# Ternary weights by ScalarE's sign and one VectorE min, and four heads written back a slab later

## The edit

The GpSimd compare is gone. ScalarE makes sign(w + thr) into the same small buffer, and VectorE makes min(w > thr, sign) from it, instead of (w > thr) - (w < -thr). GpSimd keeps only its DMA queue, in which the casts of V weights 1 and 2 now come right after the constants. ScalarE no longer empties the eight transposes of the first slab's quantised x; VectorE does, between quantisation and threshold, and TensorE's matmul for alpha comes after the sixth transpose instead of the second. Of the heads, 3, 7, 11 and 15 alone are now stored in the second slab; the other twelve are stored in the first.

```diff
+    def late(h):
+        return 1 if h % 4 == 3 else 0
     def is_cast(n):
         (kind, g), b = units[n]
-        return kind in PLAIN and (g == 0 or (kind == "H" and g == 1 and b % 2 == 1))
+        return kind in PLAIN and (g == 0 or (kind == "H" and g == late(b) == 1))
     def is_kept(n):
...
         if kind == "H":
-            return g == b % 2
+            return g == late(b)
...
 # GpSimd
-            e.wait_ge(*VD.of("thr"))
-            for u in range(4):
-                for q in range(4):
-                    i = 4 * u + q
-                    if i >= 2:
-                        e.wait_ge(*VD.of("tern", (i - 2) // 4, (i - 2) % 4))
-                    e.tensor_scalar(ostb[:, (q % 2) * 2048:(q % 2 + 1) * 2048],
-                                    fw32[u][:, q * 2048:(q + 1) * 2048], thrN[:], None, ALU.is_lt
-                                    ).then_inc(*PD.up(u, q))
-                    if u >= 2 and q == 1:
-                        cast(aside[u - 2])
+            cast(aside[0])
+            cast(aside[1])
             cast(unit_of[("V", 0), 0])
             cast(aside[2])
...
-            cast(unit_of[("H", 1), 1])
-            for g in range(2, NSL):
-                e.wait_ge(*VD.of("ev", ("P5", g - 2), 15))
-                load_x(g)
+            for g in range(2, NSL + 1):
+                if g < NSL:
+                    e.wait_ge(*VD.of("ev", ("P5", g - 2), 15))
+                    load_x(g)
                 if g == 2:
-                    for h in range(3, H, 2):
-                        cast(unit_of[("H", 1), h])
+                    for h in range(H):
+                        if late(h):
+                            cast(unit_of[("H", 1), h])
...
 # TensorE
-                if i == 1:
+                if i == 5:
                     e.wait_ge(*VD.of("acc1"))
                     e.matmul(pA[:, 0:1], onesf[:], acc1[:], start=True, stop=True).then_inc(*TD.up("alpha"))
...
 # VectorE
-                e.wait_ge(*PD.of(u, q))
+                e.wait_ge(*SD.of("sign", u, q))
...
                 e.scalar_tensor_tensor(ring[u % 3][:, cs], fw32[u][:, cs], thrP[:], tmp,
-                                       ALU.is_gt, ALU.subtract).then_inc(*VD.up("tern", u, q))
+                                       ALU.is_gt, ALU.min).then_inc(*VD.up("tern", u, q))
...
             quantise("A", 0, range(TPS))
-            e.wait_ge(*SD.of("abs", 15))
-            e.tensor_reduce(acc1[:], accw[:], AX.X, ALU.add).then_inc(*VD.up("acc1"))
+            for i in range(8):
+                if i == 6:
+                    e.wait_ge(*SD.of("abs", 15))
+                    e.tensor_reduce(acc1[:], accw[:], AX.X, ALU.add).then_inc(*VD.up("acc1"))
+                e.wait_ge(*TD.of("turn", "A", 0, i))
+                e.tensor_scalar(xTof(0)[:, i * 1024:(i + 1) * 1024], pT[i % 2][:].bitcast(F16), -MAGIC, None,
+                                ALU.add).then_inc(*VD.up("pT", i))
+                VD.note("xT", "A", 0, i)
             e.wait_ge(*TD.of("alpha"))
...
 # ScalarE
-            for i in range(8):
-                turned("A", 0, i)
+            def sign(u, q):
+                i = 4 * u + q
+                if i >= 2:
+                    e.wait_ge(*VD.of("tern", (i - 2) // 4, (i - 2) % 4))
+                e.activation(ostb[:, (i % 2) * 2048:(i % 2 + 1) * 2048], fw32[u][:, q * 2048:(q + 1) * 2048],
+                             ACTF.Sign, bias=thrP[:]).then_inc(*SD.up("sign", u, q))
+
+            e.wait_ge(*VD.of("thr"))
+            for u in range(4):
+                for q in range(4):
+                    sign(u, q)
```

More of the change, by code:

```diff
@@ L118, in kept_at @@
         if kind == "H":
-            return unit_of[("H", b % 2), b]
+            return unit_of[("H", late(b)), b]
         return unit_of[(kind if kind in PLAIN else "P1", 0), b]
@@ L197, in emit @@
         thrP = sb("thrP", 1, F32, 4)
-        thrN = sb("thrN", 1, F32, 4)
         KINDS = "ALYC"
@@ L236, in emit @@
         TD, VD, SD = count("TD"), count("VD"), count("SD")
-        PD = count("PD")
         CL = count("consts_in")
@@ L386, in _ @@
                 cast(unit_of[("P4", 0), b])
-            cast(unit_of[("H", 1), 1])
-            for g in range(2, NSL):
-                e.wait_ge(*VD.of("ev", ("P5", g - 2), 15))
-                load_x(g)
+            for g in range(2, NSL + 1):
+                if g < NSL:
+                    e.wait_ge(*VD.of("ev", ("P5", g - 2), 15))
+                    load_x(g)
                 if g == 2:
-                    for h in range(3, H, 2):
-                        cast(unit_of[("H", 1), h])
-            if NSL == 2:
-                for h in range(3, H, 2):
-                    cast(unit_of[("H", 1), h])
+                    for h in range(H):
+                        if late(h):
+                            cast(unit_of[("H", 1), h])
         @blk.tensor
@@ L409, in turn @@
                 if ti >= 2:
-                    e.wait_ge(*SD.of("pT", ti - 2))
+                    e.wait_ge(*(VD if ti < 10 else SD).of("pT", ti - 2))
                 for j in range(2):
@@ L431, in block @@
                     if k == 0 and ic % 2 == 0:
-                        e.wait_ge(*SD.of("xT", kind, g, ic // 2))
+                        e.wait_ge(*(VD if phase == ("P1", 0) else SD).of("xT", kind, g, ic // 2))
                     return e.matmul(bank(phase, k)[:], xt[:, ic * SLAB + t * 128:ic * SLAB + (t + 1) * 128],
@@ L464, in post @@
                 e.wait_ge(*VD.of("kd", g, h))
-                if ti >= 2:
-                    e.wait_ge(*SD.of("pT", ti - 2))
+                e.wait_ge(*SD.of("pT", ti - 2))
                 for t in range(TPS):
@@ L806, in _ @@
             e.wait_ge(*VD.own())
-            e.tensor_scalar(thrN[:], alph[:], -0.5, None, ALU.mult).then_inc(*VD.up())
             e.tensor_scalar(thrP[:], alph[:], 0.5, None, ALU.mult).then_inc(*VD.up("thr"))
@@ L862, in _ @@
         def _(e):
-            ti = 0
+            ti = 8
             def rstd(kind, g):
```

## The computation

```python
def ffn(x, weight):                       # used twice, with the same weight
    alpha = maximum(mean(abs(weight)), EPS)
    w_q = clip(round(weight / alpha), -1, 1)           # ternary
    beta = maximum(max(abs(x), -1, keepdims=True) / 127, EPS)
    x_q = clip(round(x / beta), -127, 127)
    return (x_q @ w_q.T) * alpha * beta

def attn(x):                              # 16 heads of 128
    q, k, v = x @ Wq.T, x @ Wk.T, x @ Wv.T             # q times K ** -0.5
    g = log_sigmoid(x @ Wg.T)
    # per token: S = S * exp(g) + k v ;  y = q S
    return layernorm(y, gamma, beta) @ Wo.T

x = x + 0.5 * ffn(layernorm(x), weight)
x = x + attn(layernorm(x))
x = x + 0.5 * ffn(layernorm(x), weight)
```

## Baseline

| | |
|---|---|
| median of 3 runs | 3595.8 us (3594.79 to 3596.15) |
| profiled execution, its own time | 3595.74 us |
| its span (slowest core) | 3594.2 us; other cores 3582.4 to 3593.7 us |
| mean granted TensorE clock | 0.982 to 0.985 |
| busy share PE, DVE, ACT, POOL | 95%, 56%, 24%, 4% |
| chain that ended last | PE 81%, DMA 8%, DVE 6% |
| cast loads of heads (ring<-wh) | 24 of 1.5 MB, median 17.9 us to landing |
| stores of heads (s_h<-ring) | 16 of 1.5 MB, median 16.4 us to landing |
| loads of ffn weights (fw<-fw) | 16 of 1 MB, median 37.0 us to landing |

### Profiler output for the unedited kernel

How to read it: one execution, slowest core, us unless ns; L and a number is a source line. 1 busy time by engine, 2 the same in 40 slices (tenths; PEclk the granted TensorE clock), 3 DMA queues, 4 the chain that set the end, 5 groups by cost and what they waited for, 6 DMA issues and landing times.

```text
span 3594.2 us, 51939 instructions; the slowest of 8 cores (3582.4 to 3594.2 us)
## 1 busy us (share of the span) xinstructions
PE 3409.6 (95%) x19426; PEld 1687.2 (47%) x19426; DVE 2011.4 (56%) x3716; ACT 874.1 (24%) x1441; POOL 128.4 (4%) x90
## 2 busy tenths in 40 slices
PE   1699999989999999999999999999999999999988
PEld 0244554445544454445544455444554445444543
DVE  4817763277633866158661776428662486614663
ACT  4022322123221232213311232212322133212320
POOL 2800000000000000000000000000000000000000
PEclk9799999999999999999999999999999999999989
DMA  7599977687336443463334533364334634344323
GB/s 213 126 226 187 210 174 226 183 195 208 141 141 205 141 147 141 155 189 132 144 147 175 174 132 141 148 197 146 141 141 147 202 132 153 141 164 158 139 102 117
DMA packets 66115, 582.40 MB, mean 162 GB/s; under 512 B 7392, under 2 KB 7424, under 8 KB 27984
## 3 DMA queue, kind: packets, MB, share of 16 engines
q1 hardware_dynamic: 56448, 507.54, 39.6%
q0 software_dynamic: 9424, 71.55, 12.6%
HBM read 566.48 MB, written 83.89 MB: 181 GB/s over the span
## 4 chain that ended last, share of the span: by engine, by line
PE 81%; DMA 8%; DVE 6%; another core or an unknown queue 2%; issue 1%; SPq 1%; ACT 1%; POOL 1%; DVEq 0%; ACTq 0%; POOLq 0%
PE pj L433 45%; PE pj L519 29%; PE pT L415 3%; DMA ring<-wh 3%; DVE ring L657 1%; DMA first<-wv 1%; DMA s_h<-ring 1%; DMA fw<-fw 1%; SPq L307 1%; DMA ring<-wo 1%; PE pP L493 1%; PE pY L503 1%; DMA ring<-s_h 1%; PE pT L468 1%
## 5 line engine op out<-in xcount | busy, mean ns | idle before, releaser
L433 PE MATMUL pj<-ring,xT 128*128 128x512 bf16 x8000 | 1779.1, 381 | 38.0 <-DVE ring L657 31.3
L519 PE MATMUL pj<-xT,ring 128*128 128x512 bf16 x6144 | 1369.4, 380 | 26.9 <-DMA ring<-s_h 12.1
L433 PEld LDWEIGHTS pj<-ring,xT 128*128 128x128 bf16 x8000 | 776.2, 98 | 946.5 <-issue 63.6
L519 PEld LDWEIGHTS pj<-xT,ring 128*128 128x128 bf16 x6144 | 590.5, 98 | 710.1 <-issue 39.4
L856 DVE SCALAR_TENSOR_TENSOR ost<-pj,coC,res 128x512 f32<-128x512 f32 x128 | 96.1, 751 | 719.8 <-PE pj L433 707.1
L909 ACT ACTIVATE lsg<-pj 128x512 f32<-128x512 f32 x128 | 76.4, 597 | 808.3 <-PE pj L519 757.2
L671 DVE TENSOR_TENSOR_SCAN Cs<-rest_s,lsg 128x512 f32<-128x512 bf16 x128 | 156.1, 1219 | 168.2 <-ACT lsg L912 168.2
L665 DVE SCALAR_TENSOR_TENSOR res<-pj,coA,res 128x512 bf16<-128x512 f32 x128 | 95.8, 748 | 179.2 <-PE pj L433 176.5
L914 ACT ACTIVATE E<-Dl 128x512 bf16<-128x512 f32 x128 | 80.6, 630 | 393.8 <-DVE sm L680 391.3
L665 DVE SCALAR_TENSOR_TENSOR res<-pj,res 128x512 bf16<-128x512 f32 x128 | 88.3, 690 | 121.8 <-PE pj L433 121.8
L415 PE MATMUL pT<-idenh_s,nb 128*128 128x128 f16 x1024 | 77.7, 225 | 78.9 <-DVE nb L621 75.0
(11 more groups left out here) (111 smaller groups left out, 2498.9 us busy)
## 6 DMA issues: line engine op xcount, KB each, us to landing
ring<-s_h SPq DMA_DIRECT2D x104, 1536.0 KB, 6.8
ring<-s_f SPq DMA_DIRECT2D x60, 2048.0 KB, 7.9
ring<-s_v SPq DMA_DIRECT2D x28, 2048.0 KB, 7.8
ring<-s_o SPq DMA_DIRECT2D x28, 2048.0 KB, 7.8
ring<-wh POOLq DMA_DIRECT2D x24, 1536.0 KB, 17.9
out<-ost SPq DMA_DIRECT2D x128, 256.0 KB, 4.1
s_h<-ring SPq DMA_DIRECT2D x16, 1536.0 KB, 16.4
fw<-fw SPq DMA_DIRECT2D x16, 1024.0 KB, 37.0
```

The costliest lines, as they stand in the source:

```text
L433: return e.matmul(bank(phase, k)[:], xt[:, ic * SLAB + t * 128:ic * SLAB + (t + 1) * 128], buf(n)[:, ic * 512:(ic + 1) * 512], start=ic == ...
L519: mm = e.matmul(bank(phase, 3 * h + j)[:], buf(n)[:, ic * 384 + j * 128:ic * 384 + (j + 1) * 128], xt[:, ic * SLAB:(ic + 1) * SLAB], start ...
```

## Measured

New time over old: 0.9905, so faster.

The changed kernel takes 3561.8 us (median of 4 runs, 3560.95 to 3565.09) against 3596.0 us before: a ratio of 0.9905, 95% interval [0.9888, 0.9922], 34 us less.

The account below looks back on a forecast made before the run. TensorE was taken as starved up to about 460 us and as the bound from there; 30 to 36 us won less 7 to 17, about 20, plus some 5 in slab two gave 3572 us, 8 in 10 between 3550 and 3588.

Parts of the forecast that it names:

- the start of the program: First slab up to the V weights: the DMA engines start on these about 30 us earlier; 30 to 36 us won.
- The working up to V: Ternary weights, first slab: first unit ends near 87 instead of 106 us, last quarter near 135 instead of 175 us.
- the first unit: First quarters of the ternary weights: compare 7.41 us, VectorE step 5.7 us each; ends near 87 instead of 106 us.
- the shortened period: Ternary steps after the first unit: each loses 2.3 us of a period of 6.0, so twelve lose 27 us.
- the 135 stated: End of the last quarter of the ternary weights: near 135 us instead of 175 us.
- That the DMA engines pass an earlier start on: First slab: DMA engines, nearly idle from 75 to 125 us, start on the V weights about 30 us earlier.
- The four added stores: First slab, twelve heads stored instead of eight: one or two longer turns per ring buffer, 7 to 17 us given back.
- its strongest case for a slower kernel: First slab: four added stores, 6 MB, stretch sixteen heads by 40 us or more, about 3605 us; slower given 0.04.
- some 5 us: Second slab: four casts fewer and four direct loads more win some 5 us.
- The sum of the prediction: Whole kernel: 30 to 36 us won less 7 to 17, about 20, and some 5 us in the second slab; 3572 us.

## Looking back

### Why the prediction was right, and where it was off

The prediction was 3572 us, between 3550 and 3588, with the start of the program as the gain; the measured 3561.8 us lies inside, 10 us below.

**The main cause, as predicted.** The change is faster because GpSimd no longer computes while VectorE makes the ternary weights. The ternary part alone, with the heads written back as before, has a ratio of 0.9908 [0.9884, 0.9931]; the whole change has 0.9905. The V matmuls of the first slab start 34.6 us earlier, where 30 to 36 were forecast. Of the sixteen VectorE steps ten fell from 4.64 us and three of the first five from 5.73 us to 2.34 us, the duration that the last step of the kernel before showed once GpSimd had finished. Putting a compare whose result nobody reads back beside twelve of the sixteen steps made these 3.9 to 5.8 us long, most of them 4.34, started V 22.3 us later and cost 24 to 26 us in all. So 22 of the 34.6 us are shown to be GpSimd's running beside VectorE. The other 12 are argued: they go with what that run did not restore, the compare beside the last steps and VectorE's waits for the compare among its first five steps, 16.2 us in the trace before. These were not taken apart, nor were the transposes and the earlier casts, which changed along with the ternary steps.

**The working up to V was right in its mechanism and off in its terms.** The prediction took a compare at 7.41 us and every step of the first unit (four steps) at 5.7 us, so that the unit ended at 106 us before and 87 after. But the compares of 7.41 us had themselves been held up (the sixteen took 5.68 us on average), every second step in that unit took 2.34 us already, and on core 0 the unit ended at 100.1 us before and 87.2 after: 12.9 us won there instead of 19. From 87 us, twelve steps of the shortened period (6.0 less 2.3 us) lead to about 131 us for the last one, not to the 135 stated; measured were 132.9 us, 42.3 earlier than before. That only 34.6 us of these reach V has a cause that the prediction did not name, although its 30 to 36 us fit it: TensorE now waits 7.0 us for the cast of the first V weights.

**That the DMA engines pass an earlier start on** was only assumed, and held. They were full in the head stage of the first slab before and after, but with the ternary part alone the gate of head 15 still came 31.5 us earlier, because the casts also began earlier, into time in which these engines had been nearly idle (0.21 of their time filled from 100 to 125 us before, 0.92 in the changed kernel).

**The four added stores were sized too low.** The prediction put 7 to 17 us on them, and 40 us in its strongest case for a slower kernel. They delayed head 15 of the first slab by 17.3 us on the old start and 19.1 us on the new one, 4.3 to 4.8 us for a store of 1.5 MB. Whether the filled DMA engines or the held ring buffers set this was not separated.

**The second slab was mis-sized by a factor of four.** The prediction gave "some 5 us" for four casts fewer, by their number. With four heads late instead of eight, the stretch from head 0 to head 4 of slab 2 took 43.2 us instead of 64.9 (61.5 with the ternary part alone), 18 to 22 us less. The number of casts is not the reason: with seven late heads instead of eight, head 1 being the one left out, the first stretch took 48.7 us, and behind head 4 the stretch to head 15 took 132.0 us in every run, with three to six late heads in it. It is the place. With heads 1 and 5 or heads 3 and 5 of the first six late the first stretch took 48 to 49 us, with head 3 alone 43.2; with 1, 3 and 5 it took over 60. Whether 1 and 3 alone would do that was not run. The trace before shows the line of waits: the store of head 1 holds up the output stores of slab 1 behind it in SyncE's queue, these the loads of x, which then run together with the cast of head 3, behind whose store the load of head 4 has to queue; TensorE waited 12.1 us for that load on core 0, and 18.1 us in all, of the 21.7. The prediction named no row of that slab. In the changed kernel the loads of x start 2 us before the gate of head 0 instead of 8 us behind it, and that wait is gone. I had then guessed that head 1 alone made it; the run with heads 1, 5, 9, 13 late lost only 5 us there, so that guess was wrong too.

**The two effects of the heads cancel.** Their part of the change costs 17 to 19 us in slab 1 and returns 18 to 22 us in slab 2. Put on the kernel before by itself it gave a ratio of 1.0003 [0.9987, 1.0019]. The sum of the prediction charged it with about 7 us in the middle (12 given back less 5 won); that is most of the 10 us by which the predicted time lay too high, the rest being a start taken at 31 to 33 us instead of 34.6. The two terms were off by 5 to 7 and by 13 to 17 us; that these errors work against each other is luck, though either alone would have left the time inside the range.

### What to carry to other kernels

When an engine's step is longer than the same step once its neighbour is idle, price the neighbour's work at the difference, even where nobody waits for its result; here that was 2.0 to 2.3 us for most steps and 22 us of the start. Price a moved transfer by where it stands in its in-order queue and by what is queued behind it, not by its size: all that eight late heads cost in the second slab, some 20 us, was lost before head 4, and nothing behind it. And a change made of two parts is worth running in two parts, since here one part carried all of the gain and the other, with effects of 19 us on either side, none.

### What the runs showed of the hardware that I had not expected

VectorE and GpSimd did not hold each other up in the same way. VectorE in the kernel before, core 0, 78 to 93 us (start us, us, instruction; this row holds two steps):

```profile
78.73 8.00 DVE L657 SCALAR_TENSOR_TENSOR ring<-fw,thrP,ost 128x2048 bf16<-128x2048 f32 x2 [5.40 <-POOL ost L373]
```

GpSimd in the same kernel, core 0, 73 to 100 us (two compares in the row):

```profile
84.64 12.82 POOL L373 TENSOR_SCALAR ost<-fw,thrN 128x2048 bf16<-128x2048 f32 x2 [0.59 <-DVE ring L657]
```

The second VectorE step of the pair began just before GpSimd, at 84.39 us, and took 2.34 us, as if alone; the GpSimd compare that began behind it, at 84.64, took 7.41 us, which is the time until that step had ended, at 86.73, and 5.3 us of its own. In the other order GpSimd lost some 0.1 us (5.55 us beside VectorE in the kernel with the compare put back, 5.46 us for the first compare of the kernel before, when VectorE had nothing to do), and the VectorE step ended 0.4 us after the compare: GpSimd 140.38 to 145.93 and VectorE 142.01 to 146.35 us.

The Trainium skill, SBUF — State Buffer, section "Summary: rules for kernel authors", says that where a VectorE instruction has two SBUF inputs and the GpSimd instruction beside it reads SBUF, the one that issues second blocks fully until the first has finished. For GpSimd as the second these rows agree. For VectorE as the second they agree only in part: its 2.34 us begun at the compare's end would have ended near 148.3 us, an estimate from these rows, and not at 146.35.
